# Token ranks and the scatter of rows inside the attention stage, gathers by row number

**Trace summary.** How to read it: one execution, slowest core, us unless ns; L and a number is a source line. 1 busy time by engine, 2 the same in 40 slices (tenths; PEclk the granted TensorE clock), 3 DMA queues, 4 the chain that set the end, 5 groups by cost and what they waited for, 6 DMA issues and landing times.

```text
span 1294.1 us, 36289 instructions; the slowest of 8 cores (1253.5 to 1294.1 us)
## 1 busy us (share of the span) xinstructions
PE 1041.6 (80%) x11129; PEld 751.4 (58%) x11129; DVE 873.1 (67%) x1715; ACT 701.9 (54%) x1757; POOL 245.9 (19%) x286
## 2 busy tenths in 40 slices
PE   0487899899989987631579999999999999997661
PEld 0265565565656554421567777777777777777210
DVE  0037888888888888731137787777877777773584
ACT  0134454554555454400666666666666666665695
POOL 3010021111112111217100011111111100003365
PEclk9998999999999997675689999999999999999875
DMA  9990223133332128544476799999999988888523
GB/s 161 202 217 14 53 64 67 50 70 66 80 67 67 50 50 156 106 105 174 127 131 106 132 174 166 170 158 159 153 176 159 157 145 136 141 149 181 196 114 130
DMA packets 43976, 161.10 MB, mean 124 GB/s; under 512 B 9360, under 2 KB 10512, under 8 KB 35600
## 3 DMA queue, kind: packets, MB, share of 16 engines
q0 software_dynamic: 26560, 126.79, 54.2%
q1 hardware_dynamic: 17232, 32.01, 8.3%
HBM read 220.55 MB, written 27.13 MB: 191 GB/s over the span
## 4 chain that ended last, share of the span: by engine, by line
PE 55%; DVE 14%; issue 12%; DMA 7%; ACT 7%; another core or an unknown queue 2%; ACTq 2%; DVEq 1%; SPq 1%; POOL 1%; POOLq 0%
PE p L1005 23%; PE p L1026 15%; DVE nmax L610 3%; DMA ones<-ones_bf 3%; ACT junk L1115 3%; DVE p_s L606 2%; DVE probT L570 2%; PE p_misc L464 2%; PE p_misc L446 2%; PE p_av L423 2%; DVE xn L635 2%; PE p_pt L407 2%; PE p_f L353 1%; DMA xg<-xg_scratch 1%
## 5 line engine op out<-in xcount | busy, mean ns | idle before, releaser
L1087 ACT ACTIVATE ht<-p,b1t 128x128 f32 x736 | 269.2, 372 | 186.1 <-PE p L1005 142.5
L1178 DVE TENSOR_TENSOR y<-p,y 128x1024 f32<-128x1024 f32 x208 | 254.7, 1224 | 110.8 <-PE p L1026 106.7
L547 ACT ACTIVATE prob<-p_s,nmax 128x384 bf16<-128x384 f32 x256 | 146.4, 577 | 206.6 <-DVE nmax L610 206.6
L1026 PE MATMUL p<-wo,ht 128*128 128x512 bf16 x896 | 230.0, 379 | 3.1 <-ACT ht L1087 1.4
L1165 DVE COPY wcopy<-wring 128x1024 bf16 x368 | 139.1, 421 | 86.1 <-PE p L1005 71.8
L1005 PE MATMUL p<-xgT_a,wring 128*128 128x128 bf16 x2048 | 142.3, 221 | 20.8 <-ACT xgT_a L1108 16.6
L1005 PEld LDWEIGHTS p<-xgT_a,wring 128*128 128x128 bf16 x2048 | 127.9, 99 | 48.5 <-issue 22.1
L1005 PEld LDWEIGHTS p<-xgT_a,wcopy 128*128 128x128 bf16 x2048 | 122.0, 98 | 23.4 <-issue 3.2
L1005 PE MATMUL p<-xgT_a,wcopy 128*128 128x128 bf16 x2048 | 130.8, 219 | 2.8 <-issue 2.8
L610 DVE TENSOR_REDUCE nmax<-p_s 128x1 f32<-128x384 f32 x256 | 129.9, 548 | 0.1
L1005 PE MATMUL p<-xgT_b,wcopy 128*128 128x128 bf16 x1792 | 116.0, 224 | 6.5 <-issue 4.0
(11 more groups left out here) (144 smaller groups left out, 1366.5 us busy)
## 6 DMA issues: line engine op xcount, KB each, us to landing
wring<-w_steps POOLq DMA_DIRECT2D x64, 1024.0 KB
xn<-x_own SPq DMA_DIRECT2D x16, 512.0 KB, 3.6
xn<-beta POOLq DMA_DIRECT2D x16, 512.0 KB, 5.3
xe_scratch<-xn SPq DMA_DIRECT2D x16, 512.0 KB, 2.9
wo<-wo_pairs POOLq DMA_DIRECT2D x16, 512.0 KB, 19.1
xg_scratch<-x1b SPq DMA_DIRECT2D x23, 256.0 KB, 30.6
xg<-xg_scratch SPq DMA_DIRECT2D x23, 256.0 KB
xT<-x_t POOLq DMA_DIRECT2D x9, 512.0 KB, 8.9
```

The source lines that it names most:

```text
L547: e.activation(t_prob[:, p0:p0 + W3], p_s[m0][:, 0:W3], AF.Exp, bias=t_nmax[:, m0:m0 + 1], accum_out=t_den[:, d0:d0 + 1]).then_inc(s_ex, 1)
L1026: mm = e.matmul(p_y[u % 2][:, half * 512:(half + 1) * 512], piece(2 * g + i2, t), t_wo[:, c0:c0 + 512], start=(i2 == 0), stop=(i2 == 1))
L1087: e.activation(h_out, p_win(n), AF.Gelu, bias=b_in).then_inc(s_gel, 1)
L1178: e.tensor_tensor(y, p_y[u % 2], y, op=ALU.add).then_inc(s_ya, 1)
```

**Old kernel.**

| | before |
|---|---|
| time, median of 3 runs | 1294.12 us (1287.42 to 1296.05) |
| profiled execution | 1295.67 us, span of its slowest core 1294.1 us |
| spans of cores 0 to 3 | 1275.9, 1287.9, 1286.5, 1294.1 us |
| spans of cores 4 to 7 | 1253.5, 1261.8, 1253.8, 1264.1 us |
| PE, DVE, ACT, POOL busy | 1041.6, 873.1, 701.9, 245.9 us |

**Task.**

```python
x = _layernorm(x + attn(x))                    # 1024 features, mask j <= i and j >= i - 256
expert_idx = argmax(x @ Wr.T)                  # Wr 8 x 1024
inter = gelu(x @ W1[expert_idx] + b1[expert_idx])   # W1 8 x 1024 x 4096, exact gelu
y = inter @ Wo + bo + x                        # Wo 4096 x 1024
x = _layernorm(_layernorm(y) * gamma + beta + x)
```

**Modification.**

- Each tile's ranks are found inside the attention loop: GpSimd makes the one-hot matrix and the running count of a tile (`attn_count`), TensorE multiplies them with two small matmuls into the bank of the transposed probabilities, and VectorE reads the rank.
- GpSimd scatters each tile's rows to row number `expert * 2048 + rank` of a larger scratch (8 x 2048 rows and 128 rows of zeros), right after the rank is known. `x1b` shrinks to 4 tiles in rotation.
- After attention only the last tile's rank, the counts and the tables are left (34 steps). Row numbers for the 23 groups are made from them, and GpSimd gathers the groups with indirect transfers, six tiles in rotation; slots with no token read a row of zeros.
- The filling of the scratch with zeros (23 transfers of 256 KB) becomes one transfer of 256 KB.
- VectorE evicts every second transposed tile, and begins its weight copies before it waits for `bo`.
- `bo`, `beta` and the token numbers are loaded after the last group is transposed; the 16 scatters of token numbers go out in steps 2 and 3.
- ScalarE evaluates one Gelu on a constant at the end of attention.

```diff
 RING = 98304
 STEPW = 16384
 PIECE = 2304
-NXG = 4
-NTAB = 38
+NXG = 6
+NX1 = 4
+EROWS = TCORE
+ZROW = NE * EROWS
+NTAB = 34
+TB_STAT = 15
+TB_DYN = 25
 NKC = 8
 PROJ_AT = (0, 1, 3, 4, 5, 6)
...
-    d_xg = nc.dram_tensor("xg_scratch", [NP * 128, C], BF16, kind="Internal").ap()
+    d_xg = nc.dram_tensor("xg_scratch", [NE * TCORE + 128, C // 2], I32, kind="Internal").ap()
...
-        e.wait_ge(s_zero, 1)
-        for j in range(NP):
-            e.dma_start(d_xg[j * 128:(j + 1) * 128, :], t_x1b[:, 15 * C:16 * C]
-                        ).then_inc(q_zero, 16)
+        e.dma_start(d_xg[ZROW:ZROW + 128, :], zero_rows).then_inc(q_zero, 16)
...
+            if t >= 2:
+                attn_count(e, t - 2)
             if t >= 1:
                 u, b = t - 1, (t - 1) % 2
-                if u == 15:
-                    e.wait_ge(q_zero, 16 * NP)
                 e.wait_ge(s_x1, u + 1)
-                e.tensor_copy(t_x1b[:, u * C:(u + 1) * C],
+                if u >= NX1:
+                    e.wait_ge(q_sc[u % NX1], 16 * (u // NX1))
+                e.tensor_copy(t_x1b[:, (u % NX1) * C:(u % NX1 + 1) * C],
                               t_xn[:, b * C:(b + 1) * C]).then_inc(s_xc, 1)
+                if t >= 2:
+                    attn_scatter(e, t - 2, xg_top)
                 e.wait_ge(s_xc, u + 1)
                 e.wait_ge(s_xtp, 2 * u + 2)
                 e.dma_start(t_xn[:, b * C:(b + 1) * C], bcast_src(d_bet, 0, C),
                             accum_op=ALU.add).then_inc(q_bt[b], 16)
-        ffn_gpsimd(e)
+        attn_scatter(e, NTT - 1, xg_top)
+        ffn_gpsimd(e, xg_top)
+
+    def bound(e, name, top):
+        r = e.alloc_register(name)
+        e.reg_mov(r, top)
+        return e.snap(r)
+
+    def attn_scatter(e, u, xg_top):
+        e.wait_ge(s_rkr, u + 1)
+        e.tensor_scalar(t_slot[:, u:u + 1], t_idx[:, u:u + 1], float(EROWS),
+                        t_rank[:, u:u + 1], op0=ALU.mult, op1=ALU.add).then_inc(s_slot, 1)
+        e.wait_ge(s_slot, u + 1)
+        e.wait_ge(s_xc, u + 1)
+        e.indirect_dma_start(
+            d_xg, IndirectOffsetOnAxis(ap=t_slot[:, u:u + 1], axis=0),
+            t_x1b[:, (u % NX1) * C:(u % NX1 + 1) * C].bitcast(I32), None,
+            bounds_check=xg_top, oob_is_err=False).then_inc(q_sc[u % NX1], 16)
 
     def attn_tensor(e):
...
+                if i == 4 and t >= 2:
+                    attn_rank(e, t - 2)
                 if n < NPAIR:
                     attn_prob_t(e, n)
                 if i == 0 and t >= 2:
@@ -400,6 +443,8 @@
     def attn_prob_t(e, n):
         if n >= 1:
             e.wait_ge(s_pe, n)
+        if n >= 21 and n % 8 == 5:
+            e.wait_ge(s_rkr, n // 8 - 1)
         for h in range(2):
             e.wait_ge(s_ex, 2 * n + h + 1)
             for kr in range(3):
@@ -407,6 +452,22 @@
                 mm = e.transpose(p_pt[:, (h * 3 + kr) * 128:(h * 3 + kr + 1) * 128],
                                  t_prob[:, c0:c0 + 128], t_identb[:])
         mm.then_inc(s_pt, 1)
+
+    def attn_rank(e, u):
+        e.wait_ge(s_oh, 2 * u + 3)
+        e.wait_ge(s_pe, min(8 * (u + 2) + 4, NPAIR))
+        rank_mms(e, p_rk, u)
+
+    def rank_mms(e, out, u):
+        e.matmul(out, t_ustr[:], t_oh[:, u * NE:(u + 1) * NE], start=True, stop=False)
+        e.matmul(out, t_ones[:], t_cum[:, u * NE:(u + 1) * NE],
+                 start=False, stop=True).then_inc(s_rkm, 1)
+
+    def attn_rank_read(e, ranks, u):
+        e.wait_ge(s_rkm, u + 1)
+        e.scalar_tensor_tensor(t_rj[:], ranks, 1.0, t_oh[:, u * NE:(u + 1) * NE],
+                               op0=ALU.mult, op1=ALU.mult,
+                               accum_out=t_rank[:, u:u + 1]).then_inc(s_rkr, 1)
 
     def attn_weigh(e, n):
...
                                  scale=-0.5).then_inc(s_rs, 1)
+        e.wait_ge(s_eps, 2)
+        e.activation(t_gj[:], t_eps[:, 0:1], AF.Gelu).then_inc(s_gt, 1)
         ffn_scalar(e)
 
...
                                   p_pt[:, 0:768]).then_inc(s_pe, 1)
+                if i == 4 and t >= 2:
+                    attn_rank_read(e, p_rk, t - 2)
                 if i == 0 and t >= 2:
                     attn_argmax(e, t - 2)
                 if t >= 1:
@@ -647,6 +713,14 @@
             e.tensor_scalar(t_xn[:, x0:x0 + C], t_xn[:, x0:x0 + C], t_stat[:, 12:13],
                             t_stat[:, 15:16], op0=ALU.subtract, op1=ALU.mult).then_inc(s_x1, 1)
 
+    def attn_count(e, u):
+        e.wait_ge(s_arg, 4 * u + 4)
+        e.tensor_scalar(t_oh[:, u * NE:(u + 1) * NE], k_iota, t_idx[:, u:u + 1], None,
+                        op0=ALU.is_equal).then_inc(s_oh, 1)
+        e.wait_ge(s_oh, 2 * u + 2)
+        e.tensor_tensor(t_cum[:, (u + 1) * NE:(u + 2) * NE], t_cum[:, u * NE:(u + 1) * NE],
+                        t_oh[:, u * NE:(u + 1) * NE], op=ALU.add).then_inc(s_oh, 1)
+
     def attn_argmax(e, u):
         a0 = 4 * u
         e.wait_ge(s_lg, u + 1)
@@ -658,6 +732,8 @@
         e.wait_ge(s_arg, a0 + 3)
         e.tensor_scalar(t_idx[:, u:u + 1], t_idxu[:, 0:1], 0.0, None,
                         op0=ALU.add).then_inc(s_arg, 1)
+        if u == NTT - 1:
+            attn_count(e, u)
 
     a_st.close()
...
@@ -819,19 +891,13 @@
     def ffn_sync(e):
         e.wait_ge(s_lg, NTT)
         e.wait_ge(s_arg, 4 * NTT - 3)
+        e.wait_ge(s_rkr, NTT)
+        e.wait_ge(s_tb, NTAB)
+        e.dma_start(t_b1[:].bitcast(F32), d_b1).then_inc(q_b1t, 16)
+        e.wait_ge(s_xt, NP)
         e.dma_start(t_ids[:], tok_rows).then_inc(q_ids, 16)
         e.dma_start(t_y[:, 15 * C:16 * C], bcast_src(d_bo, 0, C)).then_inc(q_bo, 16)
         e.dma_start(t_y[:, 14 * C:15 * C], bcast_src(d_bet, 0, C)).then_inc(q_bo, 16)
-        e.wait_ge(q_sc, 16 * NTT)
-        for j in range(NP):
-            if j >= NXG:
-                e.wait_ge(s_xt, j - NXG + 1)
-            e.dma_start(t_xg[:, (j % NXG) * C:(j % NXG + 1) * C],
-                        d_xg[j * 128:(j + 1) * 128, :]).then_inc(q_gx[j % NXG], 16)
-            if j == 3:
-                e.wait_ge(s_rkm, 1)
-                e.wait_ge(s_tb, NTAB)
-                e.dma_start(t_b1[:].bitcast(F32), d_b1).then_inc(q_b1t, 16)
         e.wait_ge(q_pm, 16 * NTT)
         e.dma_start(t_perm[:], bass.AP(d_perm.tensor, 0, [[16, 128], [2048, NTT]]),
...
-    def ffn_gpsimd(e):
-        slot_top = bound(e, "slot_top", NP * 128 - 1)
+    def ffn_gpsimd(e, xg_top):
         row_top = bound(e, "row_top", TCORE - 1)
-        e.wait_ge(s_tb, 25)
-        e.wait_ge(s_xc, NTT)
-        for t in range(NTT):
+        e.wait_ge(q_zero, 16)
+        for i in range(NX1):
+            e.wait_ge(q_sc[i], 16 * (NTT // NX1))
+        for j in range(NP):
+            e.wait_ge(s_tb, TB_STAT if j < NE else TB_DYN)
+            if j >= NXG:
+                e.wait_ge(s_xt, j - NXG + 1)
             e.indirect_dma_start(
-                d_xg, IndirectOffsetOnAxis(ap=t_slotp[:, t:t + 1], axis=0),
-                t_x1b[:, t * C:(t + 1) * C], None,
-                bounds_check=slot_top, oob_is_err=False).then_inc(q_sc, 16)
-        e.wait_ge(s_tb, 26)
-        e.wait_ge(q_ids, 16)
-        for t in range(NTT):
-            e.indirect_dma_start(
-                d_perm, IndirectOffsetOnAxis(ap=t_slotc[:, t:t + 1], axis=0),
-                t_ids[:, t * 16:(t + 1) * 16], None,
-                bounds_check=row_top, oob_is_err=False).then_inc(q_pm, 16)
+                t_xg[:, (j % NXG) * C:(j % NXG + 1) * C].bitcast(I32), None,
+                d_xg, IndirectOffsetOnAxis(ap=t_row[:, j:j + 1], axis=0),
+                bounds_check=xg_top, oob_is_err=True).then_inc(q_gx[j % NXG], 16)
         e.wait_ge(q_sp[0], 16 * 8)
         e.wait_ge(q_sp[1], 16 * 8)
         for s in range(2, NSTEP):
             w_next(e, s)
+            if s in (2, 3):
+                if s == 2:
+                    e.wait_ge(s_tb, NTAB)
+                    e.wait_ge(q_ids, 16)
+                for t in range(8 * (s - 2), 8 * (s - 1)):
+                    e.indirect_dma_start(
+                        d_perm, IndirectOffsetOnAxis(ap=t_slotc[:, t:t + 1], axis=0),
+                        t_ids[:, t * 16:(t + 1) * 16], None,
+                        bounds_check=row_top, oob_is_err=False).then_inc(q_pm, 16)
             if s % 2 == 1 and s >= 5:
                 wo_load(e, (s - 1) // 2)
             if s == 7:
...
-        e.wait_ge(s_oh, 2)
-        e.matmul(p_rank[:, 0:17 * NE], t_ustr[:], t_oh[:], start=True, stop=False)
-        for t in range(NTT):
-            nb = 16 - t
-            mm = e.matmul(p_rank[:, (t + 1) * NE:17 * NE].rearrange("p (b e) -> p b e", e=NE),
-                          t_ones[:],
-                          t_oh[:, t * NE:(t + 1) * NE].rearrange("p e -> p () e")
-                          .broadcast_to([128, nb, NE]),
-                          start=False, stop=(t == NTT - 1))
-        mm.then_inc(s_rkm, 1)
+        e.wait_ge(s_oh, 2 * NTT + 1)
+        rank_mms(e, p_rank, NTT - 1)
```

(128 more changed lines are left out.)

76 lines of the change are left out of this document (23 added, 53 removed).

**Predicted.** The prediction took the seam between attention and feed-forward, where nothing computes, as the time to win. Gains of 8.6 + 27.7 + 3 less costs of 5 and 6 made 28 us: 1266 us from 1294, range 1248 to 1285.

**Outcome.** New time over old: 1.0061, so slower.

The changed kernel took 1301.63 us (median of 15 executions; 1296.47 to 1304.37), the kernel before 1294.16 us in the same comparison. The ratio is 1.0061, with a 95% interval of 1.0047 to 1.0076: slower by 6 to 10 us, where a gain of 28 us was forecast. The profiled execution took 1300.96 us; its slowest core, core 5, has a span of 1299.4 us.

A forecast was written before the change was run, and what follows sets the result against it.

The forecast's parts named there:

- last index to ScalarE's first eviction: Seam after attention: scatters and gathers leave the path, register loads stay, so the first eviction starts near 598, gaining 8.6 us.
- some 0.3 us in each of 16 attention tiles for ranks (5 us): Attention loop: finding ranks inside each tile was estimated to cost 5 us in all.
- the pessimistic case: Whole kernel: hold returns whole, both weight loads 10 us late, ranks 1 us per tile: 1307 us; slower by over 1%: 0.06.
- Both waits go, 27.7 us: Chain behind the first eviction: moving token-number scatters later and gathering six tiles ahead of weights removes two waits, 27.7 us.
- the unnamed hold of 16.7 us: Behind the first eviction: ScalarE held 16.68 us while GpSimd issues token-number scatters; expected to go when they move later.
- a late gather of 11 us: Later in that chain: 11.05 us for a tile whose gather shares queues with new weights; expected to go.
- Scatters ahead of each of two weight loads, 6 us to the end: Later steps: eight scatters, 10 us of GpSimd, precede each of two weight loads; 6 us was allowed to reach the end.
- Every second eviction on VectorE gains 3 us: Pass over 23 windows: moving every second eviction, 1.05 us, to VectorE gains another 3 us.
- ScalarE's register loads remain on the path: Seam: ScalarE's 42 register loads stay on the path because it still waits for the whole table.
- The zero fill gave nothing: Kernel start: shrinking the 5.9 MB zero fill gains nothing, since TensorE's start at 51.02 hangs on a constant queued before it.

**Why the prediction was wrong.**

The forecast was 1266 us, from 1294 before; the kernel took 1301.6. What was expected of the seam itself came in the main, and what failed was the price of putting work into other places. The terms of the forecast beside the slower die's stages, in us:

| | forecast | measured |
|---|---|---|
| attention, to the last index (ranks) | +5 | +16.3 |
| last index to ScalarE's first eviction | -8.6 | -13.9 |
| first eviction to the last transpose (two waits, shared evictions) | -30.7 | -18.8 |
| last transpose to the first unit of Wo (`bo`, `beta`) | none | +14.8 |
| first unit of Wo to the end (scatters ahead of weights) | +6 | +7.5 |
| sum | -28 | +6 |

**The main cause.** In tile 14 of attention TensorE waited 17.0 us for the running count that GpSimd now makes. The count takes half a microsecond, but stands in GpSimd's program behind a bias add, and the bias add waits 29 us for an x tile that comes late beside 5 MB of weights. This puts the last index at 590 us where it was at 574, and eats all of the 13.9 us that the shorter seam gives. With the count alone moved ahead of the bias add the last index came at 578 us and the kernel's ratio to the one before fell from 1.0061 (1.0047 to 1.0076) to 0.9974 (0.9935 to 1.0012). The second cause is a wait of 11.7 us in step 1 of the feed-forward stage, for a weight copy that stands on VectorE behind `bo` and `beta`, whose loads the change had put behind the last transpose and so behind 2 MB of new weights in bf16 (4 MB as read). With these loads put back as well the ratio was 0.9924 (0.9873 to 0.9975), 1.4% or 18 us less than with the change. What these loads alone give is not clear of noise in the times (1.0022, 0.9985 to 1.0059); in the trace the stretch that held the wait fell by 9 to 12 us.

**The step that failed first: "some 0.3 us in each of 16 attention tiles for ranks (5 us)".** Per tile this was too much: on core 3 the twelve tiles from the first index to the thirteenth took 339.9 us before and 341.7 after, 0.15 us per tile, and with the count ahead of the bias add all the ranks cost 2.6 us. But the ranks brought a new dependence, TensorE on GpSimd, and the one tile in which GpSimd is late was not looked at. So 16.1 us were lost from the first index to the last, 13.5 of them to the late count. It could be seen in the trace of before: GpSimd's add of tile 14 had waited 27.0 us for its x tile. The 1 us per tile of the pessimistic case was a spread of the same wrong kind.

**"Both waits go, 27.7 us" (the unnamed hold of 16.7 us and a late gather of 11 us).** The late gather did go: TensorE's waits for gathered tiles behind the first come to 0.8 us on core 5 and to 5.3 us at most on the others. The hold was put down to the scatters of token numbers, with a reason no better than that they ran at the same time; that was right as a guess, since without them the kernel before took 1276.7 us, a ratio of 0.985 (0.9788 to 0.9909), and the hold was not there. The error was to think that a hold goes when its cause is moved. The change moved the scatters to steps 2 and 3, and they held the engines of the slower die there: with both misplaced waits mended, leaving the scatters out gave another 15 us (ratio 0.9924 with them, 0.9806 without). Nor did the seam get free of holds: VectorE of that die still stands up to 11.6 us there while GpSimd issues the indirect gathers, with no scatter of token numbers in the kernel. Of the 27.7 us the slower die kept 18.8 from the first eviction to the last transpose and lost 7.5 behind it.

**"Scatters ahead of each of two weight loads, 6 us to the end".** A cost was foreseen, but as late weights. TensorE waited for no weights in these steps on any core; the engines of the slower die stood in the middle of their instructions. That the size came near (7.5 us) is luck.

**"Every second eviction on VectorE gains 3 us".** Not seen. On the die without long holds the stretch from the first to the last transpose is 27.5 us before and 33.8 after. ScalarE's first eviction comes 7.7 us behind the first transpose there, for 1.1 us before, as the transposes now begin before its register loads end; without this lead it is 26.4 and 26.1 us.

**`bo` and `beta`** were not priced at all. That they moved was in the diff, and that VectorE waits for them ahead of the copies of step 1 too.

**What held.** ScalarE's register loads remain on the path: its first eviction follows the tables by 14 us on core 5. The first eviction even gained more than the 8.6 us that were forecast, 13.9, as the loads also began 2.0 us sooner behind the index and took 13.1 us for 15.9 (core 5 after, core 3 before). The zero fill gave nothing: TensorE starts at 52.98 us on core 5 after the change and at 52.96 before, both times when the same constant lands.

The Trainium skill, in DMA: Bandwidth & Descriptors, section Specifications, puts the smallest transfer for full rate at 512 B and says that shorter ones are read, modified and written. The scatters of token numbers, 64 bytes a row, are far below that. That they cost others time is shown by the kernels without them; that this is the way in which they do is shown by no run here. In the 16.7 us hold of the kernel before, their queue took 2.9% of the DMA engines' time.

The Trainium skill, in Runtime: NRT & Kernel Launch, section Instruction fetch mechanics, says that each sequencer fetches its next page of instructions through a DMA queue of its own, mostly hidden. Matmuls of one window that come one by one, with no semaphore between them, and stops of three engines at once, would fit a fetch that isn't hidden. The traces speak against it: while ScalarE stood from 607.7 to 624.4 us in the kernel before (core 3), the profile has no packet of the queues named "instruction" from 609 to 624 us, and while VectorE stood until 677.24 us in the kernel with both misplaced waits mended (core 7), none from 670.2 to 677 us. So what holds the engines stays open, as does the question why one die has it and the other hardly.

**What to carry to other kernels.**

Work that is moved under another stage brings its dependences along. Before putting half a microsecond of work on an engine that is "hardly busy", look for the longest single wait of that engine in the trace, and put the work ahead of that wait in its program: here a mean load of 19% hid a stop of 27 us. A load that is moved back is priced by the transfers that it then meets, and by what its reader's engine has to do next in its program, not by when its data are needed.

A hold that no semaphore explains has a cause that can be tested by leaving the suspect out. Until that is known, count it as moved, not as gone.

**What the runs showed of the hardware.**

The cores of one die lag behind the other's, by 25 us in 18 executions of the kernel before (medians 1287.8 and 1263.2 us), at a granted clock that is only a little lower (0.932 and 0.938 in the profile after). The lag is not in the steady part: from the weights of step 4 to those of the last step the slower die takes 469 to 470 us in the profile after, the other 471 to 474.

Part of the lag comes from 16 indirect scatters of 128 rows of 64 bytes each, 0.13 MB in all: leaving them out took 17 us from the kernel before. While they are issued, TensorE, VectorE and ScalarE of the slower die all stop, VectorE for about 11 us at a time; in the same kernel no engine of the other die has an unnamed wait of over 3 us apart from the register loads. It is not a matter of full DMA engines: they were 89% busy, with weights, at the end of that stop (670 to 677 us), but in ScalarE's 16.7 us in the kernel before the two busy queues took 7.7% and 2.9% of the time of the 16 engines.

Without them, and with both misplaced waits mended, a lag of 13 us is left between the dies (1260.9 and 1247.9 us). It lies from the first to the last transpose (38.8 and 31.1 us) and behind the last weights (125.4 and 119.1 us). In both places GpSimd issues other indirect transfers, and in the first VectorE stands for up to 11.6 us with nothing named. The kernel before, which loads the groups there with plain transfers of SyncE, has no such stop once the scatters of token numbers are left out. That the indirect gathers are what holds the engines there is suggested by this; no run left them out.
